# Decoder layer: queries and keys computed turned, new engine orders and PSUM uses, 36 unrolled slots

## The edit

- Queries and keys are computed turned, with features on the partitions: the weights are the stationary operand and two sequences (256 columns) the moving one. Even slots make the queries of two sequences, odd slots their keys. The weights are split in three parts, and their columns are reordered so that a PSUM bank holds four heads in strips of 32 partitions, one half (`a`) and the other (`ab`) of the features. The factor of the scores goes into the weights. The transposes of queries and keys are gone.
- ScalarE copies each bank (`raw`), GpSimd multiplies it by the sines with the two halves exchanged, VectorE multiplies by the cosines straight from PSUM, and GpSimd adds (VectorE in the first two slots), over the full 128 x 512.
- The scores of a head are two accumulating matmuls over 32 rows instead of one over 64; four heads take the four row strips in turn.
- There is one pipeline stage more: values (`v`) in slot s for sequence s-1, self-attention for s-2, cross-attention for s-3 and s-4. All 36 slots are unrolled.
- The step lists of all engines and the uses of the PSUM banks are new; some copies change their engine (`c.PT2` to VectorE, `c.OT` and `c.XT` to ScalarE).
- Routing starts in slot 24. The rows of the first group are sent as SENT_IN says: 1 sequence in each of slots 28 to 31, then 4, 4, 5 and 3. The clearing of the destination in HBM is issued in slot 8 (before: 3), the weights of the experts in slot 6 (before: 3). The blank tiles lie in `fw_hi`.
- Of the experts' blocks 3 are loaded within the attention phase (before: 7).

```diff
--- before.py
+++ after.py
-AHEAD = 7
+AHEAD = 3
...
-STAGE = {"f": 0, "k": 1, "a": 2, "c": 3}
+EVEN = ("f.XT0", "f.XT1")
+STAGE = {"f": 0, "v": 1, "k": 2, "a": 3, "c": 4}
...
+        xT_hi = [sb(f"xT_hi{i}", [128, 2 * S], F32R) for i in range(2)]
+        xT_lo = [sb(f"xT_lo{i}", [128, 2 * S], F32R) for i in range(2)]
+        raw = [sb(f"raw{i}", [128, 2, 2, S]) for i in range(2)]
+        crossed = [sb(f"crossed{i}", [128, 2, 2, S]) for i in range(2)]
+        qR = [sb(f"qR{i}", [128, 4, 2, 2, S]) for i in range(2)]
+        kR = sb("kR", [128, 4, 2, 2, S])
+        cosT = sb("cosT", [128, S])
+        sinT = sb("sinT", [128, 2, S])
...
+            for s in range(B + 4):
+                slot(s, s % 4, s, s - 1, s - 2, s - 3, s - 4)
...
+            if s not in SENT_IN:
                 return
-            per = -(-plan.size[0] // (B + 3 - DISPATCH_SLOT))
-            first = (s - DISPATCH_SLOT) * per
-            a, b = (first, min(first + 1, plan.size[0])) if part == 0 else (first + 1, min(first + per, plan.size[0]))
+            first = sum(n for slot, n in SENT_IN.items() if slot < s)
+            a, b = (first, first + min(SENT_IN[s], 2)) if part == 0 else (first + 2, first + SENT_IN[s])
...
+            def slot(s, r, f, v_, k, a, c):
+                p = r % 2
+                if on(f) and p == 0:
+
+                    wait(sp, x_hi_ready, f)
+                    for i in range(2):
+                        sp.dma_start(xf[i][:], x[bass.ds(f + i, 1), :, :].rearrange("a s d -> s (a d)")).then_inc(xf_loaded[i], 16)
...
+                if s == 8:
                     sp.wait_ge(blank_ready, 1 + plan.groups)
...
             def rope_sin(s, n):
+                pool.wait_ge(raw_ready, 4 * s + n + 1)
+                wait(pool, roped, 4 * s + n - 1)
+                nc.gpsimd.tensor_tensor(crossed[n % 2][:], raw[n % 2][:, ::-1], sinT[:, :, None, :].broadcast_to([128, 2, 2, S]),
+                                        ALU.mult).then_inc(sin_done, 1)
+
+            def rope_add(s, r, n):
+                if s < 2:
+                    return
+                dst = (kR if r % 2 else qR[r // 2])[:, n]
+                pool.wait_ge(sin_done, 4 * s + n + 1)
                 drained(pool, s, f"f.Q{n}")
-                part = qk[:, 8 * n:8 * n + 8, 0:ROPE].rearrange("p h (a i) -> p h a i", a=2)
-                sines = qk_sin[:, 8 * n:8 * n + 8, :].rearrange("p h (a i) -> p h a i", a=2)
-                for side in range(2):
-                    table = sin_sb[:, None, side * ROPE // 2:(side + 1) * ROPE // 2].broadcast_to([128, 8, ROPE // 2])
-                    last = nc.gpsimd.tensor_tensor(sines[:, :, side, :], part[:, :, 1 - side, :], table, ALU.mult)
-                last.then_inc(sin_done, 1)
-
-            def rope_add(b, n):
-                pool.wait_ge(sin_done, 4 * b + n + 1)
-                pool.wait_ge(cos_done, 4 * b + n + 1)
-                nc.gpsimd.tensor_tensor(qk[:, 8 * n:8 * n + 8, 0:ROPE], qk_cos[:, 8 * n:8 * n + 8, :],
-                                        qk_sin[:, 8 * n:8 * n + 8, :], ALU.add).then_inc(roped, 1)
+                nc.gpsimd.tensor_tensor(dst, dst, crossed[n % 2][:], ALU.add).then_inc(roped, 1)
...
-            def q_copy(s, n):
-                if isinstance(s, int) and s == 0 and n == 0:
-
-                    act.wait_ge(w_lo_ready[0], 1)
-
-                copy(s, f"f.Q{n}", qk[:, 8 * n:8 * n + 8, :].rearrange("p h k -> p (h k)"), DK ** -0.5 if n < 2 else 1.0)
+            def raw_copy(s, n):
+                filled(act, s, f"f.Q{n}")
+                wait(act, sin_done, 4 * s + n - 1)
+                nc.scalar.activation(raw[n % 2][:].rearrange("p a b s -> p (a b s)"), bank(f"f.Q{n}"), ACT.Copy).then_inc(raw_ready, 1)
+
+            def x_hi(s, r):
+                filled(act, s, "f.XT1")
+                nc.scalar.activation(xT_hi[r // 2][:], bank("f.XT0", 2 * S), ACT.Copy).then_inc(x_hi_ready, 2)
...
                 if on(f):
-                    copy(s, "f.T0", qT[p][:, 0:4, :].rearrange("p c s -> p (c s)"))
-                if on(k):
-                    copy(s, "k.OT0", oT[:, 0:4, :].rearrange("p c s -> p (c s)"))
+                    raw_copy(s, 3)
+                if on(c):
+                    copy(s, "c.XT", x2T[:], n=S)
                 if on(a):
                     xexp_fill(s, a, 0)
-                if on(k):
-                    copy(s, "k.OT1", oT[:, 4:8, :].rearrange("p c s -> p (c s)"))
-                if on(a):
                     xexp_fill(s, a, 1)
-                if on(f):
-                    copy(s, "f.T3", kT[p][:, 4:8, :].rearrange("p c s -> p (c s)"))
-                if on(a):
                     xexp_fill(s, a, 2)
                     xexp_fill(s, a, 3)
                 for n in splits(s):
                     if n == 0:
                         act.wait_ge(f_loaded, 32)
+                        act.wait_ge(cleared, 16 * 2 * plan.groups)
...
+            def rope_cos(s, r, n):
+                dst = (kR if r % 2 else qR[r // 2])[:, n]
+                dve.wait_ge(raw_ready, 4 * s + n + 1)
+                if isinstance(s, int) and s == 0:
+                    dve.wait_ge(tables_made, 1)
+                nc.vector.tensor_tensor(dst.rearrange("p a b s -> p (a b) s"), bank(f"f.Q{n}").rearrange("p (a s) -> p a s", a=4),
+                                        cosT[:, None, :].broadcast_to([128, 4, S]), ALU.mult).then_inc(ring.drained[ring.bank(f"f.Q{n}")], 1)
+
+            def rope_add(s, r, n):
+
+                dst = (kR if r % 2 else qR[r // 2])[:, n]
+                dve.wait_ge(sin_done, 4 * s + n + 1)
                 drained(dve, s, f"f.Q{n}")
-                nc.vector.tensor_tensor(qk_cos[:, 8 * n:8 * n + 8, :], qk[:, 8 * n:8 * n + 8, 0:ROPE],
-                                        cos_sb[:, None, :].broadcast_to([128, 8, ROPE]), ALU.mult).then_inc(cos_done, 1)
-
-            def residual(s, name, y, old, st, done):
-
-                filled(dve, s, name)
+                nc.vector.tensor_tensor(dst, dst, crossed[n % 2][:], ALU.add).then_inc(roped, 1)
...
+                def qk(n):
+
+                    if n == 0 and p == 0:
+                        drained(pe, s, "f.XT1")
+                    if isinstance(s, int) and s < 2 and n == 0:
+
+                        pe.wait_ge(w_lo_ready[p], 1)
                     dst = free(f"f.Q{n}")
-                    cols = slice(n * COLS, (n + 1) * COLS)
-                    nc.tensor.matmul(dst, xT_hi[:], w_lo[:, cols], start=True, stop=False)
-                    nc.tensor.matmul(dst, xT_lo[:], w_hi[:, cols], start=False, stop=False)
-                    done(f"f.Q{n}", nc.tensor.matmul(dst, xT_hi[:], w_hi[:, cols], start=False, stop=True))
-
-                def qk_transpose(n):
-                    pe.wait_ge(roped, 4 * f + n + 1)
-                    dst = free(f"f.T{n}")
-                    for j in range(4):
-                        last = transpose(dst[:, j * S:(j + 1) * S],
-                                         qk[:, 8 * n + 2 * j:8 * n + 2 * j + 2, :].rearrange("p h k -> p (h k)"))
-                    done(f"f.T{n}", last)
-
-                def scores(u):
-
-
-                    names = [f"k.S{2 * u + r}" for r in range(2)]
-                    if u == 0:
-                        for n in range(4):
-                            drained(pe, s - 1, f"f.T{n}")
-                    dst = [free(name) for name in names]
-                    for r in range(2):
-                        nc.tensor.matmul(dst[r], identb[:], causal[:].rearrange("p j s -> p (j s)"), start=True, stop=False,
-                                         skip_group_check=True)
-                    for j in range(4):
-                        for r in range(2):
-                            rows = slice(64 * r, 64 * r + 64)
-                            last = nc.tensor.matmul(dst[r][:, j * S:(j + 1) * S], qT[q][rows, 4 * u + j, :],
-                                                    kT[q][rows, 4 * u + j, :], start=False, stop=(j == 3),
-                                                    skip_group_check=True)
-                            if j == 3:
-                                done(names[r], last)
+                    hi, lo = xT_hi[r // 2], xT_lo[r // 2]
+                    for ab in range(2):
+                        at = (8 * p + 2 * n + ab) * S
+                        part = dst[:, 2 * ab * S:2 * (ab + 1) * S]
+                        nc.tensor.matmul(part, w_lo[:, at:at + S], hi[:], start=True, stop=False)
+                        nc.tensor.matmul(part, w_hi[:, at:at + S], lo[:], start=False, stop=False)
+                        last = nc.tensor.matmul(part, w_hi[:, at:at + S], hi[:], start=False, stop=True)
+                    done(f"f.Q{n}", last)
+
+                def values(n):
+                    if isinstance(s, int) and s == 1 and n == 0:
+
+                        pe.wait_ge(w_lo_ready[2], 1)
+                    dst = free(f"v.V{n}")
```

(173 more changed lines are left out.)

276 lines of the change are left out of this document (140 added, 136 removed), and 8 rows, old and new, of the table ring.

## What the kernel has to compute

```python
# self-attention, cut
qkv = jnp.einsum('bsm,qhdm->bqhsd', x, W_qkv)
qk = qkv[:, :2, :, :, :rope_dim]
qkv = qkv.at[:, :2, :, :, :rope_dim].set(qk * cos + _rotate_half(qk) * sin)
scores = jnp.where(causal, -jnp.inf, jnp.einsum('bhqd,bhkd->bhqk', Q, K)) / sqrt(DK)
out = jnp.einsum('bhqk,bhkd->bhqd', softmax(scores), V)
attn = jnp.einsum('bsh,dh->bsd', out.transpose(0, 2, 1, 3).reshape(B, S, H * DK), W_o)
# the layer
x = _layernorm(x + attn(x)); x = _layernorm(x + cross_attention(x, ctx)); x = _layernorm(x + experts(x))
```

## Baseline

| | |
|---|---|
| time, median of 3 runs | 1005.48 us (1002.56 to 1005.55) |
| profiled execution, its own time | 1006.11 us |
| its span | 1004.3 us |
| TensorE matmul (PE) busy | 881.1 us, 88% |
| TensorE weight load (PEld) busy | 681.1 us, 68% |
| VectorE (DVE) busy | 723.6 us, 72% |
| ScalarE (ACT) busy | 702.4 us, 70% |
| GpSimd (POOL) busy | 556.8 us, 55% |

### Its profile

The page is one execution under the profiler, slowest core; times in us unless marked ns, Lnnn a source line. Parts: engine busy times, 40 slices in busy tenths (PEclk is TensorE's granted clock), DMA queues, the critical chain, the costliest instruction groups (busy, mean ns, idle before and its releaser), DMA issues. The chain is left out here.

```text
span 1004.3 us, 23079 instructions
## 1 busy us (share of the span) xinstructions
PE 881.1 (88%) x6694; PEld 681.1 (68%) x6694; DVE 723.6 (72%) x2124; ACT 702.4 (70%) x2471; POOL 556.8 (55%) x846
## 2 busy tenths in 40 slices
PE   5999999999999999999999986999987699359990
PEld 3777777777777777777776765777765376247770
DVE  3578888888888888888887878777775367125674
ACT  3788888888878888888887874788875264025564
POOL 5665545555555545555555543788874054755551
PEclk9999999999999999999999998999997599569996
DMA  4970000000000000000000000000000410141324
GB/s 130 249 100 9 10 8 8 10 8 10 11 8 8 8 8 10 8 8 13 9 9 9 9 9 4 26 31 25 26 18 22 122 38 33 55 118 38 122 87 126
DMA packets 63300, 39.17 MB, mean 39 GB/s; under 512 B 15905, under 2 KB 60193, under 8 KB 63233
## 3 DMA queue, kind: packets, MB, share of 16 engines
q1 hardware_dynamic: 58688, 28.89, 12.1%
q0 software_dynamic: 4544, 9.45, 2.8%
HBM read 21.51 MB, written 16.81 MB: 38 GB/s over the span
## 5 line engine op out<-in xcount | busy, mean ns | idle before, releaser
L465 ACT ACTIVATE prob<-ps,negmax 128x128 f32<-128x128 f32 x512 | 181.2, 412 | 10.9 <-DVE negmax L584 10.9
L473 ACT ACTIVATE xprob<-ps,xmax 128x128 f32<-128x128 f32 x512 | 144.5, 413 | 21.2 <-DVE xmax L584 20.6
L385 POOL TENSOR_TENSOR prob<-prob,recip 128x512 f32<-128x512 f32 x128 | 137.0, 1079 | 38.6 <-DVE recip L589 38.5
L394 POOL TENSOR_TENSOR qk_sin<-qk,sin_sb 128x128 f32<-128x128 f32 x256 | 115.1, 470 | 57.8 <-ACT qk L452 57.4
L465 ACT ACTIVATION_READ_ACCUMULATOR prob<-ps,negmax 128x1 f32 x512 | 129.5, 253 | 0.0
L1518 POOL DMA_INDIRECT answered<-ysb,goes_to x78 | 76.2, 977 | 87.9 <-DVE ysb L1609 50.6
L584 DVE TENSOR_REDUCE xmax<-ps 128x4 f32<-128x512 f32 x128 | 87.2, 688 | 34.6 <-PE ps L873 34.2
L452 ACT ACTIVATE qk<-ps 128x512 f32<-128x512 f32 x128 | 74.1, 605 | 51.4 <-PE ps L790 51.4
L409 POOL TENSOR_TENSOR ve<-mv,eps 128x1 f32<-128x1 f32 x64 | 12.1, 189 | 169.9 <-DVE mv L607 169.9
L400 POOL TENSOR_TENSOR qk<-qk_cos,qk_sin 128x256 f32<-128x256 f32 x128 | 94.4, 739 | 21.2 <-DVE qk_cos L593 21.2
L788 PE MATMUL ps<-w_lo,xT_hi 128*128 128x512 f32 x192 | 92.0, 479 | 7.5 <-DVE xT_lo L618 7.5
(11 more groups left out here) (211 smaller groups left out, 2252.9 us busy)
## 6 DMA issues: line engine op xcount, KB each, us to landing
xg<-placed SPq DMA_DIRECT2D x8, 528.0 KB, 7.2
yq<-answered SPq DMA_DIRECT2D x8, 512.0 KB
placed<-blank_x SPq DMA_DIRECT2D x1, 3008.0 KB, 24.0
xf<-in_x SPq DMA_DIRECT2D x32, 64.0 KB, 1.9
xres<-in_x SPq DMA_DIRECT2D x32, 64.0 KB
cx<-in_ctx SPq DMA_DIRECT2D x32, 64.0 KB, 1.7
out_y<-yo SPq DMA_DIRECT2D x8, 256.0 KB, 2.3
placed<-blank_x SPq DMA_DIRECT2D x1, 1984.0 KB, 20.3
```

The lines of the kernel that those rows point to most:

```text
L385: nc.gpsimd.tensor_tensor(prob[:, n], prob[:, n], recip[:, n, :, None].broadcast_to([128, 4, S]), ALU.mult).then_inc(normed, 1)
L394: last = nc.gpsimd.tensor_tensor(sines[:, :, side, :], part[:, :, 1 - side, :], table, ALU.mult)
L465: last = nc.scalar.activation(prob[:, n, j, :], bank(name)[:, j * S:(j + 1) * S], ACT.Exp, bias=negmax[:, n, j:j + 1], accum_out=sums[:, n ...
L473: last = nc.scalar.activation(xprob[:, n, g, :], bank(name)[:, g * S:(g + 1) * S], ACT.Exp, bias=xmax[:, n, g:g + 1])
```

## Forecast, written ahead of the run

The prediction took TensorE to bound the kernel where the change acts, busy for 21.58 of a 22 us steady slot. From 1005.5 us it took 32 (steady saving) and 6 (routing), added 8 (added slot, opening): 975 us, range 942 to 1007.

## On the chip

The kernel now needs 0.92% more time.

The changed kernel takes 1013.39 us (median of 10 runs, 1012.05 to 1014.78), the kernel before 1004.05 us in the same comparison: ratio 1.0092, 95% interval 1.0078 to 1.0105. It is slower by 0.9%, clear of the noise, where 975 us had been forecast (range 942 to 1007). The profiled execution took 1013.49 us, its span is 1011.7 us.

What follows compares the result with a forecast made beforehand.

Steps and rivals of the forecast that it cites:

- a net 1.0 us of its work goes: Steady slot of 22 us, TensorE busy for 21.58: removed transposes less dearer scores and products save about 1.0 us.
- The transposes of queries and keys were put at 2.3 us a slot: TensorE, steady slot: sixteen transposes of rotated queries and keys go, 11.7 us in five slots, 2.3 us per slot.
- The scores were put at 3.4 us: TensorE, per slot: 2.3 us before; afterwards 2.3 if four strips overlap, 4.6 if only two; 3.4 taken.
- The products of half width: TensorE, query and key products: same columns, twice as many matmuls of half the width, 0.2 us added per slot.
- GpSimd's full-width rotation: GpSimd, per slot: sines (3.5 us) and additions (3.0 us) become full-width, about 1.08 us each, 2.2 us more.
- saved in 32 slots: Attention phase: the net saving of about 1.0 us per slot counts in 32 slots, 32 us in all.
- new orders: Routing slots: new orders of work may recover some 6 us of TensorE's idle time.
- the idle time: Routing slots: TensorE is idle for 5.7 and 4.9 of 22 us.
- The added slot and the longer opening: Ends of the attention phase: an additional slot and a longer opening cost about 8 us.
- The late sends: Late slots without rotation: the sends of rows fit into GpSimd's time; no cost in the sum.
- The strongest way to slower: Scores don't overlap (+2.3 us), products cost 1.5 more, even slots await GpSimd's last addition: about 1030 us; slower 0.13.
- the forecast sum: Whole kernel: 1005.5 - 32 - 6 + 8 = 975 us; faster 0.82, within 0.3% 0.05, slower 0.13.

## Looking back

### Why the prediction was wrong

The main cause of the outcome: the change makes a steady slot of the attention phase 1.26 us shorter (22.53 to 21.27 us), but pays more than that back at both ends. Without the sends of rows the stretch from the first to the last logits is 21.5 us shorter than before (702.7 to 681.2 us). Against this stand 15.2 us for one more pass ahead of the first scores, 10.3 us more for the forty sends of rows, which no longer hide, and 3.4 us behind the last logits: in the traces a loss of 7.4 us. The forecast was 975 us; the kernel took 1013.4.

- *TensorE bounds the steady slot, and a net 1.0 us of its work goes.* Right, and nearly in size: 1.26 us went. The terms were less good. The transposes of queries and keys were put at 2.3 us a slot by their busy time; from start to start they took 1.69 us, since spans of neighbouring matmuls overlap. The scores were put at 3.4 us and took 2.0 instead of 2.2 us: four strips of 32 rows do run side by side. The products of half width cost nothing extra (4.75 against 4.74 us). Against that stand 0.6 us of new waits of TensorE per slot, which the forecast had not. The Trainium skill, "TensorE: Matmul & The Clock Gate", Part 3 (Packing small matmuls), says that matmuls on different row strips overlap in the array; 64 records in 2.0 us, where 32 took 2.2, agree.
- *GpSimd's full-width rotation takes 1.08 us an instruction, 2.2 us more per slot.* Its eight instructions took 1.27 us each, 10.2 us instead of 6.5, so 3.7 us more. As forecast, that alone did not make GpSimd the limit: it was busy for 16.4 of the 21.3 us of a steady slot.
- *This is saved in 32 slots (32 us), and new orders win 6 us beside the routing.* Wrong. In 19 slots it brought 23.7 us, and in the three slots behind the routing 3.2 us where no sends stand in them. Beside the routing nothing was won: 137.9 us before, 140.3 us after. TensorE was idle there for 5.7 and 4.8 of 22 us before, so other work set those slots and a saving on TensorE need not show; this is read from the rows and was not tried. The forecast named the idle time, and multiplied by 32 all the same.
- *The added slot and the longer opening cost 8 us.* Wrong: the opening alone cost 15.2 us. The forecast gave no working for its 8. The added slot has only 9.0 us of TensorE's work in it, but it lasts 16.7 us, because the rest of the queries and then the four groups of keys go through ScalarE, GpSimd and VectorE one behind another, VectorE being busy for 13.7 us. With the splitting of the keys' weights (2.35 us of VectorE's preparation) moved ahead of a wait, neither this slot nor the time changed (1.0104 of before, against 1.0092).
- *The late sends fit GpSimd in slots without rotation.* Wrong, and put at nothing in the sum. With all sends moved to the last slot, the stretch from first to last logits fell from 697.6 to 681.2 us, and in the kernel before from 708.8 to 702.7 us: 16.4 us against 6.1 us for forty sends. The slots with eight sends took 25.9 and 26.4 us, and 19.7 and 20.0 us without any. In busy time the sends did fit: GpSimd was busy for 15.1 of those 25.9 us. What was missed is what waits meanwhile. Results of TensorE that fall due during a burst of sends reach VectorE late: beside four sends the first maximum over the scores started some 4 us late, which is the larger part of what such a slot lost, and a spell at TensorE's lower clock level adds 1.2 to 1.4 us.
- *Why they had hidden before.* In the kernel before, four of a slot's six sends stand beside the output projection and the router's logits. Their result too comes 1.8 us late, but a part of it is won back (VectorE's first maximum over the scores then starts 2.4 instead of 3.0 us after the logits), and six sends cost 0.7 us. Sent three sequences a slot, as before the change, the changed kernel takes 1033.6 us, and six sends cost 7 us: its list leads from the last addition into four sends beside the scores. GpSimd's fuller rotation is a part of that: with 4 us of its additions left out, the sends start earlier and each slot gave back 1.7 us. Moving the sends to the slots' ends doesn't help: it gave 1.0067 of before (1.0041 to 1.0093), which the runs don't tell apart from the change, and there the router's logits came 4.4 us late in place of the scores. Why TensorE's results are late beside sends stays open.
- *The strongest way to slower* named narrow score matmuls that don't overlap, dearer products and waits for GpSimd's last addition, at 1030 us. The first two did not happen, and in the steady part no wait of TensorE for an addition shows. The way that did, sends that stop hiding plus a full pass in the opening, was not among the ways to slower: the opening stood in the sum at 8 us and the sends at nothing.
- The last 3.4 us lie behind the last logits. The first load of the experts' rows is issued 1.7 us after them; before it was issued 13.9 us ahead of them and had landed 10.3 us ahead, because the last sends now end later. The first answer comes 12.6 instead of 11.3 us after the last logits. Late sends alone do this: in the kernel before with its sends bunched late, this stretch took 216.5 instead of 212.1 us.

Put together, the traces differ from the forecast sum by 37.4 us: 8.3 since 23.7 us were saved in the steady part and not 32 over all slots, 8.3 beside the routing (6 hoped for, 2.3 lost), 7.2 in the opening, 10.2 in the slots from there to the last logits and 3.4 behind the last logits.

### What to carry to other kernels

A saving per slot counts only in the slots that the saved engine bounds: divide the phase into opening, steady part, special slots and drain, and price each from its own rows. A new pipeline stage costs the latency of its whole chain of engines once, not the work of the engine that bounds the steady part. And when work is moved to an engine with free time, ask what else lives in that free time: here short sends that had cost 0.15 us each came to 0.4 us, and to 1.2 us in full slots. Ask too whose results fall due beside them: it was not GpSimd's time that ran out, but TensorE's results that came late.

### What the runs showed of the hardware

- A burst of indirect sends on GpSimd goes with late completions on TensorE. In the slot with four sends from 712.7 to 717.6 us, the last score matmuls start by 716.4 us and have a recorded end of 716.6 us, but the semaphore updates for their banks come between 718.4 and 718.6 us, one right behind another; without sends they come within 0.13 us. The same is seen in the kernel before beside four sends (1.8 us late), with the sends spread (up to 4.8 us late), and with eight sends in a row, where it is the router's logits (4.4 us late). In these cases the updates come 0.6 to 1.7 us after the end of the last send; of the eight in a row, other results came 1.3 to 3.6 us late while the sends still ran. The recorded ends of matmuls are modelled, so this may be work that really ran later. VectorE in that slot, which waits for the scores:

```profile
712.57 0.40 DVE L664 TENSOR_SCALAR x1c<-y,mv,rstd 128x128 f32<-128x128 f32 x1 [0.35 <-POOL rstd L429]
718.47 0.69 DVE L625 TENSOR_REDUCE negmax<-ps 128x4 f32<-128x512 f32 x1 [5.50 <-remote]
```

- VectorE is slower beside GpSimd. In the opening one and the same addition takes 0.69 us while GpSimd is idle, and 1.26 us while GpSimd multiplies from 22.07 to 23.34 us:

```profile
21.23 0.69 DVE L645 TENSOR_TENSOR qR<-qR,crossed 128x512 f32<-128x512 f32 x1
...
22.62 1.26 DVE L645 TENSOR_TENSOR qR<-qR,crossed 128x512 f32<-128x512 f32 x1
```

```profile
22.07 1.27 POOL L410 TENSOR_TENSOR crossed<-raw,sinT 128x512 f32<-128x512 f32 x1 [2.78 <-DVE qR L645]
```

  In the steady part two of VectorE's normalisations (128x128) went from 0.34 to 1.3 us, and each of them now overlaps GpSimd's multiplications by the sines, which none did before. The Trainium skill, "SBUF — State Buffer", Who interferes with whom, says that the two engines share a port pair that one instruction holds as a whole, and that a VectorE instruction with two inputs in SBUF contends for it; the addition's two durations agree.

- The granted clock took back a small gain. With the opening's step moved, TensorE was at the lower of its two levels (1.2 GHz) for 8.5 of the 17.8 us before the first output projection, instead of for 3.4 of 16.4 us, with the same matmuls in the slot ahead.
- The granted clock also fell in the slots with eight sends, each time just behind score matmuls that had taken 3.6 to 4.2 us instead of 2.0 (at 717.3 and 744.6 us): 0.87 and 0.81 over these slots, 1.00 in both without sends.
